# Another order for the end of the first layer's attention and the routing behind it

**Profiler page.** The page is one execution under the profiler, slowest core; times in us unless marked ns, Lnnn a source line. Parts: engine busy times, 40 slices in busy tenths (PEclk is TensorE's granted clock), DMA queues, the critical chain, the costliest instruction groups (busy, mean ns, idle before and its releaser), DMA issues.

```text
span 831.5 us, 16532 instructions
## 1 busy us (share of the span) xinstructions
PE 716.9 (86%) x5129; PEld 592.3 (71%) x5129; DVE 534.8 (64%) x1859; ACT 500.2 (60%) x1640; POOL 287.1 (35%) x330
## 2 busy tenths in 40 slices
PE   3999795867787998999998989989999997887597
PEld 2667674656665776787985777878778875676597
DVE  3788674556658888755547888674232046997675
ACT  2878682345558988845656645566544247774375
POOL 1310312535542545523532534522010013343355
PEclk9999997689999999999999999999999999997699
DMA  8899400223216200002222000000000040000121
GB/s 271 280 211 264 162 8 21 91 69 85 79 62 241 77 2 14 15 11 75 64 79 78 2 1 1 1 1 1 1 1 1 1 182 21 1 15 24 50 72 47
DMA packets 35142, 55.68 MB, mean 67 GB/s; under 512 B 7072, under 2 KB 26400, under 8 KB 33136
## 3 DMA queue, kind: packets, MB, share of 16 engines
q1 hardware_dynamic: 29712, 44.45, 18.2%
q0 software_dynamic: 4768, 9.91, 3.5%
q10 hardware_dynamic: 576, 0.27, 0.1%
HBM read 44.64 MB, written 19.15 MB: 77 GB/s over the span
## 4 chain that ended last, share of the span: by engine, by line
PE 56%; DVE 17%; issue 10%; ACT 8%; POOL 5%; DMA 2%; another core or an unknown queue 1%; SPq 0%; POOLq 0%; DVEq 0%; ACTq 0%
PE bank L1143 10%; PE bank L1035 7%; PE bank L1105 5%; PE bank L997 5%; PE bank L1115 5%; PE bank L1011 4%; PE bank L986 3%; POOL out L2062 3%; DVE s_xn L1322 2%; PE bank L941 2%; PE bank L1095 2%; DVE s_total L1380 2%; PE bank L1152 2%; POOL xs L2055 1%; ACT s_S L1858 1%
## 5 line engine op out<-in xcount | busy, mean ns | idle before, releaser
L2025 POOL TENSOR_TENSOR s_S<-s_S,s_inv 128x462 f32<-128x462 f32 (+2 forms) x107 | 98.3, 934 | 133.9 <-DVE s_inv L1383 132.3
L1011 PEld LDWEIGHTS bank<-s_ident,s_S 128*128 128x128 f32 x560 | 68.9, 144 | 53.5 <-issue 26.1
L1890 ACT ACTIVATE s_PT<-bank 128x512 f32<-128x512 f32 (+2 forms) x160 | 84.0, 550 | 37.2 <-PE bank L1011 22.4
L1035 PE MATMUL bank<-s_VW,s_PT 128*128 128x128 f32 (+2 forms) x800 | 100.0, 280 | 4.7 <-DVE s_x L1410 4.7
L997 PE MATMUL bank<-s_A,s_xTq 128*128 128x308 f32 (+1 forms) x256 | 99.2, 492 | 5.0 <-ACT s_S L1876 2.1
L1011 PE MATMUL bank<-s_ident,s_S 128*128 128x128 f32 x560 | 87.6, 280 | 14.7 <-ACT s_PT L1890 7.2
L1035 PEld LDWEIGHTS bank<-s_VW,s_PT 128*128 128x128 f32 (+2 forms) x800 | 95.6, 196 | 5.9 <-DVE s_x L1410 5.6
L2055 POOL DMA_INDIRECT xs<-s_xn,s_sli x64 | 62.0, 969 | 101.8 <-DVE s_sli L1485 58.1
L1105 PE MATMUL bank<-s_xeT,s_hs 128*128 128x128 f32 x360 | 53.5, 288 | 13.3 <-ACT s_xeT L1906 12.4
L1926 ACT ACTIVATE s_hT<-bank,s_b1T 128x128 f32<-128x128 f32 x184 | 52.3, 369 | 20.1 <-PE bank L1115 9.3
L1858 ACT ACTIVATE s_S<-bank,s_peak 128x77 f32<-128x77 f32 x256 | 58.7, 372 | 7.6 <-DVE s_peak L1346 3.8
(11 more groups left out here) (239 smaller groups left out, 1610.4 us busy)
## 6 DMA issues: line engine op xcount, KB each, us to landing
xs<-xs SPq DMA_DIRECT2D x8, 1122.0 KB, 24.3
s_xe<-xs SPq DMA_DIRECT2D x85, 66.0 KB
s_moe<-in_L_w SPq DMA_DIRECT2D x2, 2048.0 KB, 16.1
s_moe<-in_L_w SPq DMA_DIRECT2D x8, 512.0 KB, 6.9
s_yb<-ys_L SPq DMA_DIRECT2D x12, 256.0 KB, 3.1
s_A<-in_keys SPq DMA_DIRECT2D x4, 616.0 KB, 6.5
s_arena<-in_L_w SPq DMA_DIRECT2D x2, 1024.0 KB, 12.1
s_arena<-in_L_h SPq DMA_DIRECT2D x2, 1024.0 KB, 8.7
```

The source lines that it names most:

```text
L1011: w = turn(bank[b][:, P * (t - t0):P * (t - t0) + P], S[s][:, P * t:P * t + P], ident)
L1035: w = mm(bank[b][:, 0:P], PT[k][0:m, t, :], VW[0:m, n, t, :], start=t == 0, stop=t == nt - 1)
L1890: a(flat(PT[k][:, ts[0]:ts[-1] + 1, :]), b[:, 0:P * len(ts)], ACT.Copy).then_inc(pt_act.up(L, i, q), 1)
L2025: p.tensor_tensor(val, val, rep(inv[s][:, h0:h1], KEYS, 2), ALU.mult).then_inc(normed.up(L, i, k), 1)
```

**Timings so far.**

| | before |
|---|---|
| measured, median of 3 | 837.36 us (837.08 to 838.38) |
| the profiled execution's own time | 832.78 us |
| its span | 831.5 us |
| PE busy | 716.9 us, 86% |
| DVE busy | 534.8 us, 64% |
| ACT busy | 500.2 us, 60% |
| POOL busy | 287.1 us, 35% |
| mean granted clock of TensorE | 0.957 |
| chain that ended last, by engine | PE 56%, DVE 17%, issue 10%, ACT 8%, POOL 5% |

**Reference program.**

```python
x = x + _L0_xattn_ref(_layernorm(x), ctx, ctx, mask, Wq, bq, Wk, bk, Wv, bv, Wo, bo)   # 16 heads of 8
x = x + _L0_ffn_ref(_layernorm(x), gate_w, w_up, w_down, expert_bias)
...
# _L0_ffn_ref
scores = jax.nn.sigmoid(xf @ gate_w.T)
_, sel = jax.lax.top_k(scores + expert_bias, 2)
top_scores = jnp.take_along_axis(scores, sel, axis=-1)
def body(acc, ew):
    e, wu, wd = ew
    w_t = jnp.sum(jnp.where(sel == e, top_scores, 0.0), axis=-1)
    h = jnp.square(jax.nn.relu((xf * w_t[:, None]) @ wu.T))
    return (acc + h @ wd.T, None)
...
# the next layer: q = x @ Wq; k, v = split(context @ Wkv); softmax(q k) v @ Wout
```

**Change tried.** Only words of the first layer's order change places. The third group's transposes, gates and scoring now stand from tile 15's first scores on, its count ahead of tile 14's output `O.0.14`, and its slots ahead of `Wo.14`. The fourth group's rows are finished ahead of `Wo.15`, and the last group's rows and transposes stand ahead of the fourth group's scoring. All sixteen folds of the next layer stand behind the last group's count and scatters. No instruction is added or taken away.

```diff
--- before.py
+++ after.py
@@ -144,23 +144,23 @@
     S.0.14.0 T.0.13.0 add.0.11 max.0.14.0 O.0.12 route.0.1.6 route.0.1.9 route.0.1.7 copy.0.13.0
     S.0.14.1 T.0.13.1 T.0.13.2 copy.0.13.1 weigh.0.1.0 div.12 weigh.0.1.1 weigh.0.1.2 route.0.1.10 max.0.14.1
         copy.0.13.2 Wo.12 route.0.1.11 route.0.1.12 exp.0.14.1 add.0.12
-    S.0.15.0 T.0.14.0 stat.0.11 stat.0.12 copy.0.14.0 exp.0.15.0 max.0.15.0 div.13 O.0.13
-    S.0.15.1 max.0.15.1 T.0.14.1 T.0.14.2 send.0.4.0 send.0.4.1 copy.0.14.1 copy.0.14.2 Wo.13 xt.r.0.2 add.0.13
-        stat.0.13 send.0.5.0 send.0.5.1 send.0.6.0 send.0.6.1 send.0.7.0 send.0.7.1 exp.0.15.1 O.0.14 copy.0.15.0
-        div.14 T.0.15.0 T.0.15.1 T.0.15.2 copy.0.15.1 copy.0.15.2 Wo.14 add.0.14 route.0.2.0 sigm.0.2 stat.0.14
-        ln.r.0.3.1 route.0.2.1 route.0.2.2 route.0.2.3 route.0.2.4 route.0.2.5 route.0.2.6 ln.r.0.3.2 O.0.15 div.15
-        route.0.2.9 route.0.2.7 weigh.0.2.0 weigh.0.2.1 ln.r.0.3.3 weigh.0.2.2 send.0.8.0 Wo.15 route.0.2.10
-        route.0.2.11 route.0.2.12 send.0.8.1 send.0.9.0 send.0.9.1 send.0.10.0 ln.r.0.3.4 ln.r.0.3.5 ln.r.0.3.6
-        send.0.10.1 ln.r.0.3.7 add.0.15 stat.0.15 half.1.1.0 prod.1.1.0 xt.r.0.3 route.0.3.0 ln.r.0.4.1 ln.r.0.4.2
-        sigm.0.3 route.0.3.1 even.1.1.0 route.0.3.2 route.0.3.3 half.1.1.1 prod.1.1.1 route.0.3.4 route.0.3.5
-        route.0.3.6 route.0.3.9 weigh.0.3.0 weigh.0.3.1 weigh.0.3.2 route.0.3.7 send.0.11.0 send.0.11.1 send.0.12.0
-        send.0.12.1 route.0.3.10 route.0.3.11 route.0.3.12 send.0.13.0 send.0.13.1 ln.r.0.4.3 even.1.1.1 fold.1.1.0
-        fold.1.1.1 ln.r.0.4.4 ln.r.0.4.5 fold.1.1.2 fold.1.1.3 xt.r.0.4 ln.r.0.4.6 ln.r.0.4.7 route.0.4.0 sigm.0.4
-        fold.1.1.4 route.0.4.1 route.0.4.2 route.0.4.3 route.0.4.4 route.0.4.5 fold.1.1.5 fold.1.1.6 route.0.4.6
-        sched.0.0 route.0.4.9 weigh.0.4.0 weigh.0.4.1 send.0.14.0 weigh.0.4.2 route.0.4.10 route.0.4.11 route.0.4.12
-        sched.0.1 fold.1.1.7 fold.1.1.8 fold.1.1.9 sched.0.2 fold.1.1.10 send.0.14.1 load.L1v fold.1.1.11
-        fold.1.1.12 fold.1.1.13 fold.1.1.14 send.0.15.0 fold.1.1.15 send.0.15.1 sched.0.3 sched.0.4 sched.0.5
-        sched.0.6
+    S.0.15.0 xt.r.0.2 T.0.14.0 stat.0.11 stat.0.12 max.0.15.0 copy.0.14.0 exp.0.15.0 div.13 route.0.2.0 sigm.0.2
+        O.0.13
+    S.0.15.1 max.0.15.1 route.0.2.1 route.0.2.2 route.0.2.3 T.0.14.1 T.0.14.2 send.0.4.0 send.0.4.1 copy.0.14.1
+        copy.0.14.2 route.0.2.4 route.0.2.5 route.0.2.6 Wo.13 exp.0.15.1 add.0.13 stat.0.13 send.0.5.0 send.0.5.1
+        send.0.6.0 send.0.6.1 send.0.7.0 send.0.7.1 route.0.2.9 O.0.14 copy.0.15.0 div.14 route.0.2.7 weigh.0.2.0
+        weigh.0.2.1 T.0.15.0 T.0.15.1 T.0.15.2 copy.0.15.1 copy.0.15.2 weigh.0.2.2 route.0.2.10 route.0.2.11
+        route.0.2.12 send.0.8.0 send.0.8.1 send.0.9.0 send.0.9.1 send.0.10.0 send.0.10.1 ln.r.0.3.1 ln.r.0.3.2 Wo.14
+        add.0.14 stat.0.14 O.0.15 ln.r.0.3.3 ln.r.0.3.4 ln.r.0.3.5 div.15 ln.r.0.3.6 ln.r.0.3.7 Wo.15 xt.r.0.3
+        add.0.15 stat.0.15 route.0.3.0 sigm.0.3 ln.r.0.4.1 ln.r.0.4.2 half.1.1.0 prod.1.1.0 ln.r.0.4.3 ln.r.0.4.4
+        ln.r.0.4.5 ln.r.0.4.6 route.0.3.1 ln.r.0.4.7 xt.r.0.4 route.0.3.2 route.0.3.3 route.0.3.4 route.0.3.5
+        route.0.3.6 route.0.3.9 route.0.4.0 sigm.0.4 even.1.1.0 weigh.0.3.0 weigh.0.3.1 weigh.0.3.2 route.0.3.7
+        half.1.1.1 prod.1.1.1 route.0.3.10 route.0.3.11 route.0.3.12 send.0.11.0 send.0.11.1 send.0.12.0 send.0.12.1
+        send.0.13.0 send.0.13.1 route.0.4.1 route.0.4.2 route.0.4.3 route.0.4.4 route.0.4.5 route.0.4.6 sched.0.0
+        route.0.4.9 even.1.1.1 weigh.0.4.0 weigh.0.4.1 weigh.0.4.2 route.0.4.10 route.0.4.11 route.0.4.12 send.0.14.0
+        send.0.14.1 load.L1v send.0.15.0 send.0.15.1 fold.1.1.0 fold.1.1.1 fold.1.1.2 fold.1.1.3 fold.1.1.4 fold.1.1.5
+        fold.1.1.6 fold.1.1.7 fold.1.1.8 fold.1.1.9 fold.1.1.10 fold.1.1.11 fold.1.1.12 fold.1.1.13 fold.1.1.14
+        fold.1.1.15 sched.0.1 sched.0.2 sched.0.3 sched.0.4 sched.0.5 sched.0.6
 """
 
 SECOND_LAYER = """
```

**Outcome.** The edit cost 1.1% of the run time.

| | before | after |
|---|---|---|
| measured, median of 10 | 839.19 us (836.92 to 841.13) | 849.59 us (844.86 to 850.84) |
| ratio to before | | 1.0114, 95% interval 1.0093 to 1.0135 |
| profiled execution | 832.78 us | 845.04 us |
| granted clock of TensorE, mean | 0.957 | 0.952 |

The two medians alone would give a ratio of 1.0124, inside this interval.

A forecast was written before the change was run, and what follows sets the result against it. No engine is full; a chain of short pieces ending in GpSimd's scatters sets the pace. The last scatters were to end at 167.4 instead of 171.0, 3.6 us, taken as 3; forecast 834.4 us, range 830.5 to 838.3.

The forecast's parts named there:

- the third group's count moves into the idle stretches around tile 14: First layer's tail: with this count moved off the path between tile 15's attention and output, rows and residual sum 2.5 to 3 us earlier.
- The six moved scatters: Third group's scatters on GpSimd, which start earlier with its count: the prediction names no cost for them.
- the hole of 10.5 us at 122 us: Wait of all compute beside the second group's scatters, 10.51 us at 122.11: thought untouched, as those scatters keep their place.
- The given-back part: VectorE finishes the last group's rows before scoring the fourth group: about 1 to 1.5 us lost on the fourth group's slots.
- The gain from the folds: TensorE, folds behind the last count: the last group's scoring mostly loses its 3.69 us wait at 161.23 for transposes and gates.
- The way to a slower kernel: Early third group gains nothing, fourth group's slots come 1.5 us later, ten scatters in a row end later: 839 us.

**Why the prediction was wrong.**

The prediction said 834.4 us, faster by about 3 us; the kernel became 1.14% slower (medians of 839.19 and 849.59 us).

**The main cause.** The third group's count in front of tile 14's product with the values lets its six scatters start at 145.87, 0.26 us before tile 15's product with the values, and VectorE then waits 7.56 us for the product's signal. It starts the reciprocal at 154.53 where it started at 143.52 before. With only the count, slots and scatters of that group put back behind tile 15's product, and all else of the change left in, the ratio to the kernel before was 0.9994 (0.9972 to 1.0017) instead of 1.0114. With the third group early and the old order behind it it was 1.0156, with the folds moved alone 1.0001.

**The two parts.** With the changed order kept and only the scatters held until tile 15's product was done, the reciprocal came at 148.13 and the ratio was 1.0056 (1.0026 to 1.0087): by the ratios the meeting of tile 15's product with the scatters is about half of the loss, by the first expert's output in the profiled executions 6.4 of 8.3 us. A part of the rest lies at the count itself. TensorE took the pieces in the order of the list; it idled 2.30 us for VectorE's scoring at the count and started tile 14's product at 139.03 instead of 135.34. No run took that wait away and left the scatters early, so its size is a remainder and not a measurement of its own. How the loss splits stays open: with the scatters held 4.2 us were lost behind the experts, where the granted clock was 0.56 over ten microseconds against 1.00 in the kernel before.

**The step that failed first: the third group's count moves into the idle stretches around tile 14.** VectorE has idle time there, but TensorE's queue hasn't: a count in front of a product makes the product wait for everything that the count waits for. Rows and residual sum of the last tiles were to come 2.5 to 3 us earlier; the fourth group's rows ended at 156.58 instead of 147.91, 8.7 us later.

**The six moved scatters were put at nothing, and that failed too.** The prediction held the hole of 10.5 us at 122 us, in which all compute waits, to be untouched, since the second group's scatters keep their place. That was true, but the hole was taken for a property of that place. It comes with TensorE's work beside scatters. With the second group's scatters held in the kernel before, tile 13's reciprocal came at 123.20 instead of 132.64. The question to ask of it was which other product the moved scatters would run beside.

**The given-back part** was put at 1 to 1.5 us on the fourth group's slots, for VectorE finishing the last group's rows first. It was small next to the rest: with the count put back and this order kept, the fourth group's first scatter was at 156.25, against 156.55 in the kernel before.

**The gain from the folds** was to be most of a wait of 3.69 us for the last group's gates. With the folds moved alone its slots came 0.3 us earlier and the time didn't change (1.0001). The wait itself fell to 2.49 us only, and the count behind it took 0.8 us longer, beside a granted clock of 0.50 where it had been 0.67. With the count put back and the new tail kept, the last group's gates and count reached the other engines 2.8 and 2.5 us late beside the fourth group's scatters, and its first scatter was at 166.43 against 166.02.

**The way to a slower kernel** was named as the fourth group's slots being 1.5 us late, at 839 us. The direction and the place were right, the slots were late, but by 9.7 us (165.78 against 156.11), and for another reason: the wait at the count and the wait for tile 15's product, where the prediction had the order of the last two groups. The chance of 0.18 was for a slower kernel of any cause.

**What to carry to other kernels.**

When a wait in a trace has no named releaser, look at what the other engines do during it, and treat it as a cost that follows that work when the order changes. Where GpSimd scatters in long rows, put them where TensorE has nothing on the path that waits. A piece moved ahead on an in-order engine brings its own waits with it, so compare the time at which its inputs are ready with the start of what it is put in front of.

**What the runs showed of the hardware.**

- TensorE's results reached the other engines late beside GpSimd's indirect scatters. VectorE waited 10.5 us for tile 13's product beside eight scatters, and 1.1 us with these held; 7.6 us for tile 15's beside six, and 1.8 us with these held. Other pieces were late by less, counted from the profile's end of TensorE's rows: 2.7 us for transposes within a row of fourteen, 3.5 us for a tile's product at 93.25 in the kernel before, whose reciprocal came at 96.76 in the middle of the first group's eight. Plain arithmetic on GpSimd didn't do it in the one execution that tried. It doesn't strike every piece: in the kernel before, the fourth group's transposes at 147.96 reached ScalarE at 148.90 between scatters. In the kernel before no instruction fetch shows in the DMA rows between 118 and 136 us, so the hole doesn't look like a wait for instructions. What in a scatter sets it off, and whether TensorE computes late or only its signal is late, stays open.
- GpSimd's multiplies stretched VectorE's small instructions: two of 0.17 and 0.16 us in the changed kernel took 1.18 and 1.74 us beside them, and ended where a multiply did; a third, at the change from one multiply to the next, kept its 0.16 us. The Trainium skill, page "SBUF — State Buffer", section "Who interferes with whom", says that a VectorE instruction with two SBUF inputs contends with a GpSimd instruction that reads SBUF. The trace agrees: the two took 1.0 and 1.6 us longer, less than the 1.95 us of one multiply (7.81 us for four).
- A gain ahead of the experts was not kept whole. With the second group's scatters held the first expert output came at 179.58 against 181.26, 1.7 us early, and by 322 us only 0.2 us of it was left in that execution.
